# Prelude in parts, quantiser in groups of 16 tokens, and the recurrent product split in two

### What does this kernel compute?

```python
# conditioning: a demodulated product
ys  = cond / sqrt(128)
d   = rsqrt((ys * ys) @ (weight * weight) + 1e-8)
e   = ((x * ys[:, None, :]) @ weight) * d[:, None, :]
for i in range(6):                       # six layers
    e = attn_layer(shift_tokens(e), ...) + e     # 16 heads of 64, windows of 32
    e = ffn_layer(shift_tokens(e), ...) + e
x = x + e
h = cond                                 # a recurrent cell over 256 tokens
for t in range(256):
    m = concat([x[:, t], h], -1) @ W_cell + b_cell     # 256 x 256
    g = sigmoid(m[:, :128] + 1.0); c = tanh(m[:, 128:])
    h = g * h + (1.0 - g) * c;  ys[t] = h
# blocks of 32 features of ys and of the weight are rounded to a 6-bit grid, with one scale each
x = x + dequant(mx_quantize(ys)) @ dequant(mx_quantize(w_out)).T + b_out
```

### Which lines change?

The loads get semaphores of their own and are issued from two queues, x in two halves. In place of x, the conditioning weight is scaled by the condition, once for each sample. The evictions are divided between VectorE and ScalarE. The cell's constants are prepared after the first unit. In the recurrence the product of the state is made as the sum of two products, of kept with half the weight and of new with minus the weight. Two warm products stand for three, and the quantiser takes 16 tokens, so that a round of its 14 operations falls into every 16 steps; the copy of the quantised tokens moves to ScalarE. Input parts are made in pieces of 16 tokens.

```diff
-            dve.wait_ge(loaded, 16 * N_LOADS)
+            dve.wait_ge(ld_cond, 16 * 2)
...
-            for b in range(B):
-                link(dve.tensor_scalar(xm[:, b, 1:T + 1], xf[:, b, :], cnd[:, 1, b:b + 1], None, ALU.mult))
+            for b in range(B):
+                dve.tensor_scalar(wb[:, b, :], wc_s[:], cnd[:, 1, b:b + 1], None, ALU.mult).then_inc(wb_ready, 1)
...
+            for b in range(B):
+                if b % GB == 0:
+                    pe.wait_ge(ld_x[b // GB], 16)
+                pe.wait_ge(wb_ready, b + 1)
+                for half in range(2):
+                    mm = pe.matmul(big[64 * half:64 * half + 64, 2 * (b // 4), 256 * (b % 4):256 * (b % 4) + 256],
+                                   wb[:, b, 64 * half:64 * half + 64], xfull[:, b, 1 - half:1 - half + T],
+                                   start=True, stop=True, skip_group_check=True)
...
+            def load_first(k, name):
+                act.dma_start(wqkv_s[:, INNER * k:INNER * (k + 1)], (wq, wk)[k][0]).then_inc(s_w[name], 16)
...
+                cell_link(dve.tensor_scalar(cellk[:], cellh[:], 0.5, None, ALU.mult))
+                cell_link(dve.tensor_scalar(celln[:], cellh[:], -1.0, None, ALU.mult))
...
-                pe.wait_ge(h_ready, n + 1)
-                recurrent(at, cellh, hist[:, n - 1, :] if n > 0 else h0[:]).then_inc(cell_mm, 1)
+                if n == 0:
+                    pe.wait_ge(h_ready, 1)
+                    mm = recurrent(at, cellh, h0[:])
+                else:
+                    pe.wait_ge(kept_ready, n)
+                    recurrent(at, cellk, kept_part[:, n % 2, :])
+                    pe.wait_ge(new_ready, n)
+                    mm = recurrent(at, celln, new_part[:, n % 2, :])
+                mm.then_inc(cell_mm, 1)
...
-                if t == 1 and k > 0:
-                    dve.wait_ge(y_tr, k + 1)
-                if 1 <= t <= QSTEPS:
-                    if k == 0:
-                        quantise(t - 1, 4, wq_s[:], 0)
-                    else:
-                        quantise(t - 1, 16, states, QSTEPS * k)
+
+                if 1 <= r <= QSTEPS or r == 15 and m > 1:
+                    waited = n + 2
+                    dve.wait_ge(h_ready, waited)
+                if 1 <= r <= QSTEPS:
+                    quantise(r - 1, m - 1)
+                if r == 15 and m > 1:
+                    finish(m - 2)
...
-STEP_WARMERS = 3
+STEP_WARMERS = 2
```

More of the change, by code:

```diff
@@ L193, in build @@
         ready = sem("ready")
-        loaded = sem("loaded")
+        ld_cond = sem("ld_cond")
+        ld_x = [sem(f"ld_x{g}") for g in range(NG)]
+        ld_tab = sem("ld_tab")
+        ld_id = sem("ld_id")
+        ld_small = sem("ld_small")
+        ld_cell = sem("ld_cell")
+        squared = sem("squared")
+        wb_ready = sem("wb_ready")
+        mm_cond = sem("mm_cond")
+        mm_x = sem("mm_x")
+        x_first = [sem(f"x_first{g}") for g in range(NG)]
+        masks_ready = sem("masks_ready")
+        cell_set = sem("cell_set")
         dve_at = sem("dve_at")
-        pe_at = sem("pe_at")
         act_at = sem("act_at")
@@ L207, in build @@
         fin_ready = sem("fin_ready")
-        stored = sem("stored")
-        N_LOADS = 14
+        stored = [sem(f"stored{j}") for j in range(4)]
         UNITS = [(l, c, g) for l in range(L) for c in range(NC) for g in range(NG)]
@@ L243, in _ @@
         def _(sp):
[L244 to L252, removed]
+            sp.dma_start(cnd[:, 0, :], condT).then_inc(ld_cond, 16)
+            sp.dma_start(wc_s[:], w_cond).then_inc(ld_cond, 16)
+            for g in range(NG):
+                sp.dma_start(xf[:, GB * g:GB * g + GB, :], xT[:, GB * g:GB * g + GB, :]).then_inc(ld_x[g], 16)
+            sp.dma_start(base_tab[:], tables).then_inc(ld_tab, 16)
+            sp.dma_start(small_s[:], smalls.rearrange("l p k -> p l k")).then_inc(ld_small, 16)
             def load_part(l, k, name):
@@ L271, in _ @@
             load_w2(0)
+            for dst, src in ((cellx[:], w_cell[0:P, :]), (cellh[:], w_cell[P:2 * P, :]), (cellb[:], b_cell),
+                             (bo_s[:], b_out), (h0[:], condT),
+                             (wq_s[:], w_out.rearrange("o (k j) -> o k j", k=4))):
+                sp.dma_start(dst, src).then_inc(ld_cell, 16)
             def more(u):
@@ L302, in _ @@
                     load_w2(UNITS[z + 1][0])
[L304 to L307, removed]
+            for m in range(GROUPS):
+                sp.wait_ge(fin_ready, m + 1)
+                sp.dma_start(outT[:, P * m:P * m + P], fin[:, P * (m % 4):P * (m % 4) + P]).then_inc(stored[m % 4], 16)
+            for j in range(4):
+                sp.wait_ge(stored[j], 16 * (GROUPS // 4))
         @block.gpsimd
         def _(pool):
[L312 to L318, removed]
+            pool.memset(consts[:, 2:3], 1e-8)
             pool.memset(warm[:], 1.0)
+            pool.memset(xfull[:, :, 0], 0.0)
             pool.memset(floor[:], 1e-24)
@@ L324, in _ @@
             pool.memset(consts[:, 0:1], float(9.5 * np.log(2.0)))
-            pool.memset(consts[:, 1:2], 1e-5)
-            pool.memset(consts[:, 2:3], 1e-8).then_inc(ready, 1)
+            pool.memset(consts[:, 1:2], 1e-5).then_inc(ready, 1)
+            for g in range(NG):
+                pool.memset(kT[g][:, 0], 0.0)
+            pool.memset(v[1][:, 0, :], 0.0)
+            pool.memset(x1[:, :, 0], 0.0)
+            pool.memset(spread_w[:], 1.0 / D)
+            pool.memset(ones[:], 1.0).then_inc(ready, 1)
             for n in names:
@@ L428, in _, with last_tokens @@
         def _(pe):
-            pe.wait_ge(dve_at, 5)
-            pe.matmul(low[:, 0, 0:B], wc2[:], cnd[:, 2, :], start=True, stop=True).then_inc(pe_at, 1)
-            pe.wait_ge(dve_at, 13)
+            pe.wait_ge(squared, 2)
+            pe.matmul(low[:, 0, 0:B], wc2[:], cnd[:, 2, :], start=True, stop=True).then_inc(mm_cond, 1)
             pe.wait_ge(ready, 1)
-            for half in range(2):
-                rows = slice(64 * half, 64 * half + 64)
+            for b in range(B):
[6 more added lines that the diff above has]
+                                   start=True, stop=True, skip_group_check=True)
+                if b % GB == GB - 1:
+                    mm.then_inc(mm_x, 1)
+            def last_tokens():
                 for b in range(B):
[L437 to L440, removed]
+                    mm = pe.matmul(low[64:P, 1, b:b + 1], wb[:, b, 64:P], xfull[:, b, T:T + 1], start=True, stop=True,
+                                   skip_group_check=True)
+                mm.then_inc(mm_x, 1)
             def warm(n):
@@ L601, in _ @@
                     project("Q0", 0, a)
+                if i == 0:
+                    last_tokens()
                 if t is not None:
@@ L698, in input_piece @@
-            def input_piece(k, blk, piece):
+            def input_piece(blk, piece):
+                bank = 512 * (blk % 2)
+                out = big[:, 0, bank:bank + 512].rearrange("p (t q b) -> p t q b", q=2, b=B)
                 if piece < 2:
-                    input_bias(blk, piece)
-                else:
[L702 to L721, removed]
+                    pe.matmul(out[:, :, piece, :], cell_diag[:, D * piece:D * piece + D],
+                              ones[:].rearrange("p (t b) -> p t b", b=B),
+                              start=(piece == 0), stop=False, skip_group_check=True)
+                else:
+                    half, t0 = (piece - 2) // 2, 16 * (piece % 2)
+                    pe.matmul(out[:, t0:t0 + 16, half, :], cellx[:, D * half:D * half + D],
+                              xf[:, :, TB * blk + t0:TB * blk + t0 + 16].rearrange("p b t -> p t b"),
+                              start=False, stop=False, skip_group_check=True)
@@ L730, in recurrent, with turn_states, turn_quantised @@
                 return mm
-            pe.wait_ge(dve_at, CELL_AT)
-            for half in range(2):
-                input_bias(0, half)
+            def turn_states(m):
+                pe.wait_ge(h_ready, 16 * (m + 1) + 1)
+                pe.wait_ge(q_at, QSTEPS * (m + 1))
+                pe.matmul(big[:, 1, 0:P], hist[:, 16 * m:16 * m + 16, :].rearrange("p t b -> p (t b)"), half_id[:],
+                          start=True, stop=True, skip_group_check=True).then_inc(y_tr, 1)
+            def turn_quantised(m):
+                pe.wait_ge(q_at, QSTEPS * (m + 2))
+                if m >= 0:
+                    pe.wait_ge(xd_ready, m + 1)
+                pe.transpose(big[:, 2, 0:P], qz.rearrange("p k j -> p (k j)"), id_f[:]).then_inc(xd_tr, 1)
@@ L735, in _, with output @@
+            def output(m):
+                pe.wait_ge(xd_ready, m + 2)
+                if m > 0:
+                    pe.wait_ge(fin_ready, m)
+                pe.matmul(big[:, 2, 512:512 + P], wdT[:], xdT[:], start=True, stop=True,
+                          skip_group_check=True).then_inc(out_mm, 1)
+            pe.wait_ge(cell_set, CELL_AT)
+            for piece in range(2):
```

(150 more changed lines are left out.)

129 lines of the change are left out of this document (41 added, 88 removed).

### Where does the old version spend its time?

The page is one execution under the profiler, slowest core; times in us unless marked ns, Lnnn a source line. Parts: engine busy times, 40 slices in busy tenths (PEclk is TensorE's granted clock), DMA queues, the critical chain, the costliest instruction groups (busy, mean ns, idle before and its releaser), DMA issues.

```text
span 2064.6 us, 102503 instructions
## 1 busy us (share of the span) xinstructions
PE 1912.0 (93%) x46435; PEld 1260.3 (61%) x46618; DVE 1570.3 (76%) x2521; ACT 1036.0 (50%) x1797; POOL 1246.1 (60%) x1531
## 2 busy tenths in 40 slices
PE   3899999999999999999999999999999988999996
PEld 1466666666666666666766666666667665444443
DVE  3788888888888888888888888887888872354554
ACT  1556565565556565656565656565556552111111
POOL 2877777777667776767777767776778760000000
PEclk9899999999999999999999999999999997999998
DMA  3010111110101010111001110011010100000000
GB/s 111 13 44 24 44 46 52 45 44 24 64 34 61 27 45 23 65 44 45 34 34 54 44 54 34 34 44 54 34 55 28 40 34 22 2 2 7 7 8 7
DMA packets 22673, 76.87 MB, mean 37 GB/s; under 512 B 3680, under 2 KB 5216, under 8 KB 21984
## 3 DMA queue, kind: packets, MB, share of 16 engines
q1 hardware_dynamic: 22240, 70.30, 9.2%
HBM read 18.91 MB, written 1.05 MB: 10 GB/s over the span
## 4 chain that ended last, share of the span: by engine, by line
PE 89%; issue 4%; DVE 2%; ACT 0%; POOL 0%; DVEq 0%; POOLq 0%; ACTq 0%
PE big L453 25%; PE big L505 14%; PE big L462 8%; PE low L519 8%; PE big L445 7%; PE low L559 7%; PE big L481 7%; PE big L727 4%; PE low L569 3%; PE big L475 2%; PE low L528 1%; PE low L534 1%; PE big L695 1%; PE big L718 0%; PE big L705 0%
## 5 line engine op out<-in xcount | busy, mean ns | idle before, releaser
L453 PE MATMUL big<-wqkv_s,x 128*128 128x512 f32 x1152 | 566.7, 622 | 20.8 <-issue 11.4
L337 POOL TENSOR_TENSOR rot<-rot 128x1024 f32<-128x1024 f32 x192 | 453.5, 2362 | 67.2 <-DVE rot L1016 66.8
L359 POOL TENSOR_TENSOR rot<-rot,rn 128x1024 f32<-128x1024 f32 x192 | 365.6, 1904 | 11.6 <-POOL rn L353 0.2
L505 PEld LDWEIGHTS big<-v,probT 32*32 32x32 f32 x24576 | 261.8, 104 | 162.5 <-issue 122.4
L505 PE MATMUL big<-v,probT 32*32 32x64 f32 x24576 | 308.6, 225 | 42.2 <-issue 37.4
L453 PEld LDWEIGHTS big<-wqkv_s,x 128*128 128x128 f32 x1152 | 208.2, 194 | 209.4 <-issue 183.8
L799 ACT ACTIVATE sq<-big 128x1024 f32<-128x1024 f32 x192 | 196.8, 1025 | 161.4 <-PE big L453 161.4
L1015 DVE TENSOR_TENSOR rot<-big,tab 128x1024 f32<-128x1024 f32 x192 | 232.9, 1213 | 43.9 <-ACT sq L799 34.9
L1025 DVE TENSOR_REDUCE ss<-sq 128x16 f32<-128x1024 f32 x192 | 229.6, 1214 | 18.2 <-ACT sq L799 16.8
L1016 DVE TENSOR_TENSOR rot<-big,tab 128x1024 f32<-128x1024 f32 x192 | 232.7, 1212 | 0.0
L1052 DVE STREAM_TRANSPOSE oT<-big 128x1024 f32<-128x1024 f32 x96 | 119.5, 1245 | 142.1 <-PE big L505 142.0
(11 more groups left out here) (127 smaller groups left out, 2612.5 us busy)
## 6 DMA issues: line engine op xcount, KB each, us to landing
kT<-kT SPq DMA_DIRECT2D x48, 512.0 KB, 3.4
v<-v SPq DMA_DIRECT2D x48, 512.0 KB, 3.5
wqkv_s<-wk SPq DMA_DIRECT2D x6, 512.0 KB, 3.5
wqkv_s<-wq SPq DMA_DIRECT2D x6, 512.0 KB, 3.5
wqkv_s<-wv SPq DMA_DIRECT2D x6, 512.0 KB, 3.7
wo_s<-wo SPq DMA_DIRECT2D x6, 512.0 KB, 3.5
w_s<-w SPq DMA_DIRECT2D x6, 341.0 KB, 3.1
w_s<-w SPq DMA_DIRECT2D x6, 192.0 KB, 2.5
```

What stands on the lines that cost most here:

```text
L337: pool.tensor_tensor(rot[:, buf, :], rot[:, buf, :], rot2[:, buf, :], ALU.add).then_inc(s["add_" + name], 1)
L359: pool.tensor_tensor(kv_order(rot[:, buf, :]), kv_order(rot[:, buf, :]), rn[:, t, :].unsqueeze(2).broadcast_to([P, HEADS, DH]), ALU.mult). ...
L453: mm = pe.matmul(big[:, slot, 512 * half:512 * half + 512], x[:, g, 2 * c + w].rearrange("p b i -> p (b i)"), wqkv_s[:, INNER * k + 512 * ...
L505: mm = pe.matmul(big[32 * row:32 * row + 32, slot, 256 * b + 64 * q:256 * b + 64 * q + 64], probT[32 * b:32 * b + 32, w, h % 2, h // 2, ha ...
```

### How long did it take before?

| | us |
|---|---|
| time, median of 3 (2044.74 to 2054.73) | 2050.4 |
| profiled execution: time, span | 2066.44, 2064.6 |
| first projection of the first unit starts | 34.62 |
| layers end, first recurrent product | 1760.50 |
| recurrence, 1760.50 to the last state at 2047.61, start to start | 287.1 |
| last state to the end of the span | 17.0 |
| one quantiser operation on 512 columns, on 128 | 0.69, 0.28 |
| four turns, copy, eight products, last addition in the tail | 1.12, 0.69, 2.08, 1.07 |
| granted TensorE clock, as a share of full speed: 0 to 30 us, 30 to 40, 1774 to 2046 | 1.00, 0.66, 1.00 |

### What was expected?

The prediction took each recurrence step to be bound by a dependent chain of 1.10 us, with PE only waiting. Gains of 18 (prelude), 13 (recurrence) and 7 (tail) summed to 38 us, so 2012 us, 8 times in 10 between 1998 and 2029.

### What happened to the run time?

Run time went down by 2.5%.

The changed kernel takes 2001.2 us (median of 4 runs, 1988.45 to 2003.41) against 2050.78 us before (4 runs): ratio 0.9748, 95% interval 0.970 to 0.9796, so 2.0 to 3.0% faster. Its profiled execution took 2003.41 us with a span of 2001.5 us.

What follows compares the result with a forecast made beforehand.

Steps and rivals of the forecast that it cites:

- the term of the recurrence: 256 steps of the cell: a step goes from 1.12 to about 1.07 us, gain 13 us, range 0 to 30.
- they occupy PE for 0.24 us, so the new products start at 1.06: Recurrence step: kept products start at 0.82 us after the step's first product and hold PE 0.24 us, delaying the new products.
- the state leaves the chain: Recurrence step: the state drops out of the dependent chain of 1.10 us, which alone would save about 0.20 us.
- The three long-operation quantiser rounds also vanish from the steps: Recurrence: without these rounds in the steps, the mean of 1.12 us a step becomes about 1.07.
- The prelude, 18 us: Program start: first projection at 16 us instead of 34.62, less 1 us for constants; gain 18 us, range 14 to 22.
- 1 us back for the cell's constants: Prelude term: preparing the cell's constants inside the first units costs 1 us of the gain.
- The tail, 7 us: From the last turn to the store: 17 us becomes about 9.5 with operations of 128 columns, gain 7 us.
- The other side, a lower clock: Recurrence: two warm products lower TensorE's clock, a step costs 0.3 us more, about 2100 us; slower by over 0.5% had 0.07.

### Why was the prediction right, and where it was not?

The kernel became faster as forecast, and 2001.2 us lies in the range. The forecast of 2012 us was a sum of 38 us; measured are 49.6, because the term of the recurrence was far too small (13 us, measured 35.5) and that of the prelude too large (18 us, measured some 14). That the total stayed in the range was in part luck: the range allowed the recurrence a gain of 0 to 30 us, and it gained more.

**The main cause.** The recurrence (the 256 steps of the cell, from its first product to its last state) went from 287.1 to 251.6 us at the same granted clock of 1.00, 35.5 us, since a step fell from 1.10 to 0.95 us. Two parts of the change do this together, and neither does it alone. The recurrent product, made of the kept and the new part apart, shortens the chain through the state. The loss of the third warm product (warm products fill TensorE's waits and are not used) makes room on TensorE for the second group of products. From the first to the last Tanh, the traces give:

| | three warm products | two warm products |
|---|---|---|
| product of the state | 286.2 us (kernel before) | 283.4 us (old kernel), 309.3 us (rest as changed) |
| kept and new part apart | 297.8 us (old kernel), 293.2 us (rest as changed) | 250.6 us (changed kernel) |

The split alone in the old kernel made it slower (ratio 1.0064, 1.0042 to 1.0086), two warm products alone left it at 0.9979 (0.9956 to 1.0002), and the changed kernel with the product put back whole came out at 0.9999 (0.9981 to 1.0018), in part because the granted clock fell to 0.50 in seven stretches of it. The rest of the change, smaller input parts and quantiser groups, makes 4.6 us of difference where three warm products and the split are the same (297.8 and 293.2). A step is the longer of two rounds. The chain takes 1.10 us whole (1.17 in the changed kernel, where VectorE waits on two semaphores for the state instead of one) and 0.95 split. TensorE's own round, by the rows of the changed kernel with three warm products, is 0.12 us from kept to new products, 0.25 to the warm ones and 0.75 to the next kept ones, 1.12 us. By the same rows it is an estimated 1.00 without the kept group, and some 0.2 less, 0.9, with both groups and two warm products: so the bound is the chain before (1.10), TensorE with the split alone (1.12), and the chain again with both (0.95).

**The step that failed: "they occupy PE for 0.24 us, so the new products start at 1.06".** The 0.24 us was read from the first recurrent product to the first warm one behind it. From one group of eight small products to the next it is 0.12 us (1742.36 to 1742.48), and with the kept products made twice the most frequent step grew by 0.13. So the new products start at 0.95 and not at 1.06, and the term was 35.5 us instead of 13. The Trainium skill, page "TensorE: Matmul & The Clock Gate", section "The mechanism" of Part 3, says that products in different small tiles of the array overlap, with starts about 4 ns apart. The trace agrees in kind: the group's 16 product instructions are followed by the next group after 120 ns, 7.5 ns each.

**That the state leaves the chain and that this alone would save about 0.20 us:** half right. The chain lost 0.15. But "PE does nothing but wait" overlooked that in the kernel before the three warm products ended 0.03 us before the next step's products began (1867.39 by the modelled end, and 1867.42); TensorE had no room for another group of products. I put down nothing for the third warm product's loss but a risk, and it was necessary: with three, the changed kernel's recurrence took 42.6 us more.

**"The three long-operation quantiser rounds also vanish from the steps":** the premise was wrong. The mean step was 1.12 us where most took 1.10 because of fourteen steps of 1.50 us, and these are the steps with an input part of 256 columns (1.11 us on TensorE), two of them in each of seven blocks of 32. A step with a quantiser operation of 0.68 us and no such part took 1.09 to 1.10 us. The fourteen are gone because the input parts are made in pieces of 16 tokens, which saves some 6 us (14 x 0.4). That is about given back: steps of 1.08 to 1.17 us stand at the borders of the groups of 16 tokens, where TensorE turns the quantised tokens, steps with a piece or a small product take 1.00, and three others take 1.21 to 1.34.

**The prelude, 18 us.** The first projection starts at 13.2 us and not at 16, which gains 21.4. "1 us back for the cell's constants" was too little. They occupy VectorE for 6.7 us in the first unit, two of them lasting 2.26 and 1.80 us where 0.23 were needed before, ending with the GpSimd operation that runs beside them. The page "SBUF — State Buffer" of the Trainium skill, section "SBUF: two separate sides", says that VectorE and GpSimd share a pair of ports under an exclusive lock: of a GpSimd operation and a VectorE operation that runs in a 2-port perf mode, or has two inputs in SBUF while the GpSimd operation reads SBUF, the one that starts first holds the pair for the whole instruction, and the other is blocked. The trace agrees with that in order and time: the two long operations began 0.18 and 0.24 us after a GpSimd operation, and the one between them, which began 0.02 us ahead of one (45.96 and 45.98), took 0.23 us. In which mode they ran no row shows. With the new prelude the layers took about 7 us longer up to the first Tanh (means of five traces against three, whose ranges touch), and 51.4 to 52.7 us instead of 43.4 to 45.7 in the first unit alone, so the net is near 14. That the constants are the cause is read from the timeline; no kernel had them moved alone.

**The tail, 7 us.** Right: 17.0 to 9.4 us, 7.6 gained.

**The other side, a lower clock.** It did not come, 1.00 throughout. It was near: with two warm products and the product whole in the changed kernel, where a step takes 1.17 us, the clock switched between 1.00 and 0.50, and the recurrence took 309.3 us. All seven falls come where six steps out of eleven run no warm product, because pieces of the input parts stand in for them. At the lower clock the steps took 1.25 to 1.49 us, so 0.1 to 0.3 more, where the forecast had 0.3. With two warm products in the old kernel, a step of 1.10 us and four or five such steps in 32, the clock stayed at 1.00 and the recurrence took 283.4 us. Whether the length of the step or the missing warm products decide is not shown.

21.4 - 7 + 35.5 + 7.6 is 57.5 us, where the medians give 49.6 and the interval of the ratio about 42 to 62. What the layers take varies by several us from one trace to the next, and the rest of the difference stays unexplained.

### What carries over to other kernels?

In a loop of short steps write down two rounds, that of the dependent chain and that of each engine's own work, fillers included: where they nearly tie, shortening one alone gives nothing, and both parts must be changed and tested together. Before a long step is put down to an operation, look at what every engine does in it: here fourteen long steps belonged to input parts on TensorE and not to the quantiser on VectorE. Price a group of small operations by the distance to the next group of the same kind, not by the distance to whatever follows. Small set-up work moved out of a prelude is free only where its engine is idle, and on VectorE beside GpSimd it may last many times as long.

### What did the hardware show that was not expected?

- With the kept products made twice (96 small instructions in a step, products and loads, instead of 64), TensorE stood still for 113.7 us in 164 places with nothing that the profile shows to wait for, against 0.5 us in 2 places. The recurrence took 366.0 us, where the products themselves would have made about 284 (250.6 + 255 x 0.13). Of its 56 stops over 0.36 us, 54 end 1.1 to 1.6 us after a packet of instructions has landed. That the instructions arrive too slowly fits this; no run tried it.
- With two warm products the granted clock stayed at 1.00 in the old kernel (steps of 1.10 us, four or five of 32 without a warm product) and in the changed one (0.95 us, six of 32). It fell to 0.50 in seven stretches of 10 to 17 us with the product whole in the changed kernel (1.17 us, six of 32), each time between the first and the last of those six.
- The state's operation began 0.19 us after the one before it with one semaphore to wait for, and 0.27 us with two.
- With the split product, the third warm product lengthened the step by 0.17 us (0.95 to 1.12) of the 0.23 that it adds to the warm products' row (0.59 for two, 0.82 for three).
